# The gather of the second experts: slot numbers spread by TensorE products, rows in expert-major order

### Which function is being tuned?

```python
def _L1_ffn_ref(x, gate_w, w1, w2):            # x: layernorm of (64, 64, 128); e = 8
    k = int(EXPERT_CAPACITY * t / e)           # 2 * 64 / 8 = 16
    scores = jnp.einsum('ntd,ed->nte', x, gate_w)
    probs = jax.nn.softmax(scores, axis=-1)
    g, m = jax.lax.top_k(probs.transpose(0, 2, 1), k)      # (64, 8, 16): gains, chosen tokens
    batch_idx = jnp.arange(n)[:, None, None]
    xin = x[batch_idx, m]                                  # the gather
    h = jnp.einsum('nekd,edf->nekf', xin, w1)
    h = jax.nn.gelu(h, approximate=False)
    h = jnp.einsum('nekf,efd->nekd', h, w2)
    out = jnp.zeros((n, t, d), dtype=x.dtype).at[batch_idx, m].add(g[..., None] * h)
    return out
```

### What was edited?

`route1` no longer sends the slot numbers through memory for the comparison. It adds the token's batch offset (0 or 64, a new iota `batch_i`) to the found numbers and keeps them as `chosen`, in bfloat16, with one (tile, expert) per partition. In each round of the gather eight products, each with one column of the identity broadcast to 128 columns as weights, copy eight partitions of `chosen` to all partitions in a PSUM bank, and VectorE compares from there. Columns within a round now run by expert, then batch, then slot (before: batch, slot, expert), and a round takes tiles `r` and `16 + r` (before: `2r` and `2r + 1`). The layout of `XG` is as before. Two banks are used for the spread and six, in three pairs, for the gather (before: eight, in four pairs). The loop is unrolled. The copies of the numbers and gains that the scatter needs still go through memory.

```diff
 # route1
-        in_pair = a.sb("in_pair", [64, P], BF16)
-        T.sent, T.rest_loaded = a.sem("sent"), a.sem("rest_loaded")
+        batch_i = a.sb("batch_i", [P, 2, 2, CAP], I32)
+        batch_f = a.sb("batch_f", [P, 2 * 2 * CAP])
+        T.sent = a.sem("sent")
...
             @block.sync
-                sp.wait_ge(pair_ready, 1)
-                send(T.pair_dram, in_pair)
-                sp.wait_ge(T.sent, 4 * 16)
-                first = 4 * 4 * P
-                sp.dma_start(T.pair_row[:, 0:first], T.pair_dram[0:first].partition_broadcast(P)).then_inc(loaded, 16)
                 sp.wait_ge(cols_ready, 1)
                 send(T.eight_dram, T.in_eight)
                 send(T.gain_dram, T.gain)
-                sp.dma_start(T.pair_row[:, first:], T.pair_dram[first:].partition_broadcast(P)).then_inc(T.rest_loaded, 16)
-                sp.wait_ge(loaded, 16)
...
             @block.gpsimd
+                pool.iota(batch_i[:, :, :, :], pattern=[[0, 2], [SEQ, 2], [0, CAP]], base=0, channel_multiplier=0)\
+                    .then_inc(iotas, 1)
...
             @block.vector
-                dve.wait_ge(iotas, 2)
+                dve.wait_ge(iotas, 3)
+                chain(dve.tensor_copy(batch_f[:, :], batch_i[:, :, :, :].rearrange("p q b k -> p (q b k)")))
...
                 dve.sem_inc(found, 1)
+                dve.tensor_tensor(T.chosen[:, :], where_f[:, :, :].rearrange("p s k -> p (s k)"), batch_f[:, :], ALU.add)
 
                 dve.wait_ge(back, 1)
-                dve.tensor_scalar(in_pair[:, :], i_ps[:, :], b2[:, 0:1], None, ALU.add).then_inc(pair_ready, 1)
 # experts1
-        def gathered(v, h):
-
-            return bank[2 * v + h][:, :].rearrange("p (b k e) -> p b k e", b=4, e=E)
+        PAIRS = TILES // 2
+
+        def gathered(r, h):
+
+            return bank[2 * (r % 3) + h][:, :].rearrange("p (q e n) -> p q e n", q=2, e=E)
+
+        def columns(r, h):
+
+            return XG[h][:, :, :, :].rearrange("p e (q r b) k -> p r q e (b k)", q=2, r=PAIRS)[:, r]
...
             @block.tensor
-                def gather(r, v):
+                def spread(r):
+
+                    at_least(pe, picked, r - 1)
+                    for e in range(E):
+                        n = r * E + e
+                        last = pe.matmul(bank[6 + r % 2][:, e * 64:(e + 1) * 64], T.identB[:, n:n + 1].to_broadcast([P, P]),
+                                         T.chosen[:, :], start=True, stop=True)
+                    last.then_inc(spread_done, 1)
+
+                def gather(r):
                     pe.wait_ge(picked, r + 1)
-                    at_least(pe, g_high, r - 3)
-                    at_least(pe, g_low, r - 3)
+                    at_least(pe, g_high, r - 2)
+                    at_least(pe, g_low, r - 2)
+                    by_pair = pick[r % 4][:, :].rearrange("p (e q n) -> p q e n", e=E, q=2)
                     for h in range(2):
-                        for t in range(2):
-                            last = pe.matmul(bank[2 * v + h][:, t * 2 * P:(t + 1) * 2 * P],
-                                             T.XHL[:, ds(2 * r + t, 1), h, :].rearrange("p a d -> p (a d)"),
-                                             pick[v][:, t * 2 * P:(t + 1) * 2 * P], start=True, stop=True)
+                        for q in range(2):
+                            last = pe.matmul(gathered(r, h)[:, q, :, :], T.XHL[:, q * PAIRS + r, h, :], by_pair[:, q, :, :],
+                                             start=True, stop=True)
                     last.then_inc(g_done, 1)
-                gathers(pe, gather, 0)
+                spread(0)
+                for r in range(PAIRS):
+                    if r + 1 < PAIRS:
+                        spread(r + 1)
+                    gather(r)
...
             @block.scalar
-                def gather(r, v):
+                for r in range(PAIRS):
                     act.wait_ge(g_done, r + 1)
-                    act.copy(XG[0][:, :, ds(4 * r, 4), :].rearrange("p e b k -> p b k e"), gathered(v, 0)).then_inc(g_high, 1)
-                gathers(act, gather, 0)
+                    act.copy(columns(r, 0), gathered(r, 0)).then_inc(g_high, 1)
...
             @block.vector
-                def gather(r, v):
-                    if not isinstance(r, int) or r < TILES // 2:
-                        if isinstance(r, int) and r == 3:
-                            dve.wait_ge(T.rest_loaded, 16)
+                for r in range(PAIRS + 1):
+                    if r < PAIRS:
+                        dve.wait_ge(spread_done, r + 1)
                         at_least(dve, g_done, r - 3)
-                        dve.tensor_scalar(pick[v][:, :], T.pair_row[:, ds(r * 4 * P, 4 * P)], T.iotaP[:, 0:1], None,
-                                          ALU.is_equal).then_inc(picked, 1)
-                    if not isinstance(r, int) or r > 1:
-                        q = r - 2
-                        dve.wait_ge(g_done, q + 1)
-                        dve.tensor_copy(XG[1][:, :, ds(4 * q, 4), :].rearrange("p e b k -> p b k e"),
-                                        gathered((v - 2) % 4, 1)).then_inc(g_low, 1)
-                gathers(dve, gather, 2)
+                        dve.tensor_scalar(pick[r % 4][:, :], bank[6 + r % 2][:, :], T.iotaP[:, 0:1], None, ALU.is_equal)\
+                            .then_inc(picked, 1)
+                    if r > 0:
+                        dve.wait_ge(g_done, r)
+                        dve.tensor_copy(columns(r - 1, 1), gathered(r - 1, 1)).then_inc(g_low, 1)
```

More of the change, by code:

```diff
@@ L1564, in route1 @@
         v_ps = a.ps("v_ps", [64, P])
-        (shifted_ready, exp_ready, probs_ready, turned, step, found, back, cols_ready, loaded, iotas, pair_ready) = (
+        (shifted_ready, exp_ready, probs_ready, turned, step, found, back, cols_ready, iotas) = (
             a.sem(n) for n in ("shifted_ready", "exp_ready", "probs_ready", "turned", "step", "found", "back",
-                               "cols_ready", "loaded", "iotas", "pair_ready"))
+                               "cols_ready", "iotas"))
         with nc.Block() as block:
@@ L1667, in experts1 @@
         out_d = T.out.rearrange("b s d -> (b s) d").rearrange("(n p) d -> p n d", p=P)
-        (picked, g_done, g_high, g_low) = (a.sem(n) for n in ("picked", "g_done", "g_high", "g_low"))
+        (spread_done, picked, g_done, g_high, g_low) = (
+            a.sem(n) for n in ("spread_done", "picked", "g_done", "g_high", "g_low"))
         (h_done, gelu_ready, high, low, y_done, y_high, y_low) = (
@@ L1716, in _ @@
             def _(sp):
-                sp.wait_ge(T.sent, 12 * 16)
+                sp.wait_ge(T.sent, 8 * 16)
                 for d, dst in ((T.gain_dram, gain_col), (T.eight_dram, eight_col)):
@@ L1743, in step @@
                         if isinstance(s, int) and s == 0:
-                            pe.wait_ge(g_high, TILES // 2)
-                            pe.wait_ge(g_low, TILES // 2)
+                            pe.wait_ge(g_high, PAIRS)
+                            pe.wait_ge(g_low, PAIRS)
                         for c in range(C1):
@@ L1939, in build @@
         clear_semaphores(nc)
-        T.pair_row = a.sb("pair_row", [P, BATCH * CAP * E], BF16)
-        T.pair_dram = nc.dram_tensor("pair_dram", [BATCH * CAP * E], BF16, kind="Internal").ap()
+        T.chosen = a.sb("chosen", [P, 2 * 2 * CAP], BF16)
         T.eight_dram = nc.dram_tensor("eight_dram", [BATCH * CAP * E], F32, kind="Internal").ap()
```

### Where does the old version spend its time?

One profiled execution on the slowest core, in us unless ns is written; L12 is line 12 of the kernel. 1 busy time (PEld: TensorE's weight loads), 2 busy tenths in 40 slices (PEclk: granted clock), 3 DMA queues, 4 the chain that ended last, 5 costly groups with the idle time before them and its releaser, 6 DMA issues. The chain is left out here.

```text
span 850.0 us, 24247 instructions
## 1 busy us (share of the span) xinstructions
PE 661.9 (78%) x8082; PEld 568.2 (67%) x8097; DVE 623.4 (73%) x1731; ACT 531.0 (62%) x1064; POOL 363.2 (43%) x427
## 2 busy tenths in 40 slices
PE   5679999999859748999999950577848144999887
PEld 3358999999749647999999940355638011777665
DVE  7966777777676845888888843477656498899987
ACT  4756666777624766888888840343523198888853
POOL 6345555555453017888886007778226000000000
PEclk9989999999855987999999985887965555999989
DMA  8796779994043403333334111222000300000012
GB/s 205 101 129 113 113 109 110 110 110 57 0 115 89 133 14 81 102 92 95 104 89 64 34 54 49 71 60 69 22 1 0 103 3 1 1 0 0 0 33 68
DMA packets 78410, 57.46 MB, mean 68 GB/s; under 512 B 13824, under 2 KB 73632, under 8 KB 78208
## 3 DMA queue, kind: packets, MB, share of 16 engines
q1 hardware_dynamic: 71360, 42.65, 28.2%
q0 software_dynamic: 5824, 13.51, 6.5%
q10 hardware_dynamic: 1152, 0.33, 0.2%
HBM read 26.10 MB, written 9.39 MB: 42 GB/s over the span
## 5 line engine op out<-in xcount | busy, mean ns | idle before, releaser
L902 POOL DMA_INDIRECT part_xs<-rows_dram,part_source x78 | 82.5, 1058 | 67.8 <-DVEq L1148 45.5
L402 POOL TENSOR_TENSOR front_split<-front_probs,front_split 128x512 bf16<-128x512 f32 x64 | 72.9, 1158 | 82.0 <-ACT front_probs L661 82.0
L1393 POOL DMA_INDIRECT attend_rows<-ys_dram,build_slot x64 | 63.8, 997 | 63.2 <-POOLq L117 44.7
L1301 ACT ACTIVATE experts_gated<-experts_g_ps,build_gb 102x256 f32<-102x256 f32 x156 | 64.9, 466 | 26.1 <-PE experts_g_ps L1273 25.5
L1334 DVE SCALAR_TENSOR_TENSOR experts_z<-experts_u_ps,build_ub,experts_gated 102x256 f32<-102x256 f32 x156 | 67.6, 477 | 15.0 <-issue 8.0
L1285 PE MATMUL experts_y_ps<-part_WD,experts_hh 102*128 x936 | 63.9, 222 | 7.3 <-issue 5.2
L1273 PE MATMUL experts_g_ps<-experts_xt,part_WG 128*102 128x256 bf16 x468 | 65.4, 277 | 0.2 <-DVE experts_xt L1320 0.2
L1285 PEld LDWEIGHTS experts_y_ps<-part_WD,experts_hh 102*128 102x128 bf16 x936 | 56.9, 98 | 12.7 <-issue 9.6
L1273 PE MATMUL experts_u_ps<-experts_xt,part_WU 128*102 128x256 bf16 x468 | 64.6, 275 | 0.0
L1326 DVE TENSOR_TENSOR experts_hh<-experts_hidden,experts_hh 102x512 bf16<-102x512 f32 x78 | 58.5, 787 | 1.7 <-ACT experts_hidden L1310 1.4
L658 ACT ACTIVATE front_split<-front_st 128x512 bf16<-128x512 f32 x64 | 38.5, 601 | 28.9 <-PE front_st L522 28.9
(11 more groups left out here) (318 smaller groups left out, 1779.3 us busy)
## 6 DMA issues: line engine op xcount, KB each, us to landing
front_K<-front_k_planes SPq DMA_DIRECT2D x96, 128.0 KB, 4.6
front_Q<-front_q_planes SPq DMA_DIRECT2D x96, 64.0 KB, 4.3
ys_dram<-experts_ys SPq DMA_DIRECT2D x39, 128.0 KB
experts_w<-in_L_ffn_w_dram POOLq DMA_DIRECT2D x16, 256.0 KB, 3.5
front_scores<-in_ctx_dram SPq DMA_DIRECT2D x8, 256.0 KB, 5.3
build_X<-in_x_dram SPq DMA_DIRECT2D x8, 256.0 KB, 5.4
rows_dram<-build_XHL SPq DMA_DIRECT2D x8, 256.0 KB, 2.3
attend_cg<-build_ctxT SPq DMA_DIRECT2D x8, 256.0 KB, 2.3
```

What stands on the lines that cost most here:

```text
L402: pool.tensor_tensor(by_half(split[w][:, 1, :], part), by_bank(probs[:, part, :]), by_half(split[w][:, 0, :], part), ALU.subtract).then_in ...
L902: pool.indirect_dma_start(T.xs[q % AHEAD][:, s, :], None, T.rows_dram[:, :], bass.IndirectOffsetOnAxis(ap=T.source[:, b:b + 1].bitcast(U32 ...
L1301: last = act.activation(gated[j][:, c * ST:(c + 1) * ST], g_ps[j][0:R0, c * ST:(c + 1) * ST], ACT.Identity, bias=one(T.gb[:, ds(e, 1), j * ...
L1393: pool.indirect_dma_start(rows[g % 2][:, t, k, :], None, T.ys_dram[:, :], bass.IndirectOffsetOnAxis(ap=T.slot[:, k, g * G + t:g * G + t + ...
```

### How long did it take before?

| what | before |
|---|---|
| time, median of 3 runs (lowest to highest) | 852.5 us (851.67 to 853.88) |
| time of the profiled execution | 851.98 us |
| span of the profiled execution | 850.0 us |
| PE busy, share of the span | 661.9 us, 78% |
| DVE busy, share of the span | 623.4 us, 73% |
| 681 to 718 us: PE, DVE, ACT busy in these 37 us | 13.51, 36.39, 34.30 us |
| granted TensorE clock, 627 to 718 us | 0.50 |
| granted clock, 718 to 721 us; PE busy in these 3 us | 0.64; 3.00 us |
| granted clock, 721 to 800 us | 1.00 |
| idle before the gather's first pick (DVE; until block start, until the numbers landed) | 9.3, 1.7 us |

### What did the forecast say?

The prediction took the gather to be bound by evictions, not products. An earlier start and 16 rounds of about 25 us bring the experts forward 22 us, less 0.5 us of prologue: 831 us, range 824 to 841.

### What happened to the run time?

New time over old: 0.9696, so faster.

| | before | after |
|---|---|---|
| time, median (lowest to highest) | 852.09 us (851.6 to 853.88) | 827.17 us (824.08 to 827.71) |
| ratio, 95% interval | | 0.9696 (0.9668 to 0.9724) |
| span of the profiled execution | 850.0 us | 825.2 us |
| mean granted clock | 0.861 | 0.878 |

The kernel is 24.9 us faster, inside the range. Views of the lines of the kernel after that answer to the earlier trace rows: VectorE's comparison and eviction, ScalarE's eviction, and the gather's products.

What follows compares the result with a forecast made beforehand.

Steps and rivals of the forecast that it cites:

- The gather was bound by its evictions: Gather of the second experts: VectorE's evictions, 2.42 us each, 16 times, would fall near 0.59 us with runs of 32 neighbours.
- Expert-major rows: Gather: rows ordered by expert make the eviction's target runs of 32 neighbours, so an eviction takes near 0.59 us.
- The trip through memory: Before the gather: without the slot numbers' way through memory, the gather can start near 669.5 us instead of 674.8.
- The length of a round at half clock: Gather: 2.0 us a round, bound by TensorE, with 1.05 us for four gather products and 0.95 for eight added.
- The length of a round at full clock: Gather: 1.3 us a round, bound by VectorE, with eviction near 0.59 us and comparison about 0.6 us.
- The clock: TensorE's clock rises a few us into the gather; half clock throughout would start the experts at 704 us, not 696.
- The sum: Gather: 16 rounds take about 25 us, and the experts begin near 696 us instead of 717.9, 22 us less.
- The longer iota prologue: Start of the kernel: the longer iota code was put at a cost of 0.5 us.
- The way to slower: Gather: 64-byte runs evict as slowly as single elements, 16 rounds of 3.2 us, 856 us in all; slower 0.03.

### Why was the prediction right, and which terms were off?

The prediction was 831 us for a kernel that took 827.17 us (852.09 before). Its main mechanism was right. The forecast was 3.8 us too high; the step that it had wrong is the length of a round while TensorE's clock was at half.

*The gather was bound by its evictions: right, and this is the main cause of the outcome.* The forecast was that evictions writing runs of neighbours would take near 0.59 us in place of 2.42, 16 times on VectorE. The old ones wrote 2-byte elements 2 KB apart. With the kernel before changed in nothing but the order in which the evictions go over PSUM, expert by expert, so that they write runs of 64 neighbours, the eviction took 0.68 us and the kernel 829.37 and, side by side with the kernel after, 828.32 us. With the kernel after changed back in that order alone, the eviction took 2.40 us and the kernel 852.57 us, the time of before. The Trainium skill's page "Advanced Engine Details and Errata", section "SBUF Cachelines", says that SBUF works in lines of 16 bytes and that an access to another line each time pays a penalty. The trace agrees in kind: 2422 ns against 677 ns for the same 512 elements.

*"Expert-major rows" were credited with the fast evictions: only half the mechanism.* The rows' order in PSUM doesn't matter to the evictions. Those that read PSUM 32 bytes apart took 682 ns on VectorE, against 677 ns in order. What matters is the order of writing.

*The trip through memory: the start was right, its worth was not.* The forecast was that the gather would start 5.3 us earlier (669.5 in place of 674.8 us). Counted from the conversion of the found numbers it started 4.7 us earlier (6.5 in place of 11.2 us). But the prediction counted that as gain. With the old eviction order it was worth nothing: 852.57 us with the spread and the rest of the change, 852.75 us for the kernel before in the same session, since the rounds grew from 2.45 to 2.85 us. With the new one it was worth 1.3 us (827.05 against 828.32 us), which the intervals don't separate. The start is paid for by the comparison: out of PSUM in float32 it takes 0.74 us, out of SBUF in bfloat16 0.34 us. From its first comparison to the experts' first product the gather took 21.4 us with the spread and 18.5 us without it, and the latter includes a wait for the rest of the numbers until 682.2 us.

*The length of a round at half clock: wrong.* It was put at 2.0 us, bound by TensorE: 1.05 us for the four gather products and 0.95 us for the eight added ones. Measured were 1.28 us from round to round at a granted clock of 0.50. With the kernel before changed in the eviction order alone, four gather products took 0.90 us a round at half clock when they ran without a break, so the eight added ones cost about 0.4 us, an estimate from these two rounds (1.28 less 0.90). VectorE was as full as TensorE: in the 2.40 us from 675.6 us, VectorE was busy for 2.39 and TensorE for 2.40 us.

*The length of a round at full clock: right, but by two errors that cancel, so by luck in part.* Forecast were 0.59 us for the eviction, 0.6 us for the comparison (no row was given for it) and 1.3 us for the round. Measured were 0.68, 0.74 and 1.26 us. The instructions' records overlap, by 0.16 us a round here, and by 0.47 us before, where a round was 2.45 us and not 2.42 + 0.49. Starts give the round; durations don't.

*The clock: right that it rises, but little hung on it.* It was forecast to rise a few us into the gather, and the time with half clock throughout was put at 8 us more for the gather (704 us for the experts' start in place of 696). With rounds of 1.28 us at half clock against 1.26 at full, 16 of them differ by 0.3 us, an estimate from these two. The granted clock was 0.50 from 673.1 to 678 us, 0.89 in the next two, and 1.00 from 680 us, after TensorE had been busy for 4.47 of 4.90 us. With the kernel after's evictions made to go slot by slot again it stayed near half, at 0.54 from 676 to 716 us, although the same products were there: TensorE was busy for 19.0 of these 40 us.

*The sum: the term that was mis-sized is the length of the gather.* Its 16 rounds were put at about 25 us; at its full-clock price of 1.3 us they would have been 20.8 us, so some 4 us were set aside for half clock and the start. From the first comparison to the end of the last eviction they took 21.0 us (673.7 to 694.7 us). The experts began at 695.1 us, as forecast (696), but in an execution whose routing began 3.2 us later than in the one it was reckoned from. Counted from the conversion of the numbers the gain is 26.4 us (54.3 less 27.9), where 22 was forecast. Less than that, 24.9 us, reached the measured time; the stages before the conversion and after the experts' first product vary from one execution to the next (in two profiles of the kernel after, the latter took 130.1 and 133.2 us). The longer iota prologue was put at 0.5 us; from the tile iota to the conversion it is 36.1 us before and 36.5 after.

*The way to slower, runs of 64 bytes that evict as slowly as single elements:* they didn't, at 677 ns. Its price of 3.2 us a round and 856 us was too high as well: with the kernel after made to evict slowly again a round took 2.85 us and the kernel 852.57 us.

### What carries over to other kernels?

When an eviction also reorders, choose its order of going so that it writes contiguous runs, and let the out-of-order side be the read from PSUM; here that three-line edit was worth nearly all of the change (828.32 us with it alone, 827.05 us with everything, 852.75 us before). Before a gain is credited to a transfer that is taken off the path, ask what the stage behind it is paced by: the gather started 4.7 us earlier, and with slow evictions nothing of it reached the end. Read the length of a round from start to start, because the records of neighbouring instructions overlap: 2.42 and 0.49 us made a round of 2.45 us.

### What was not expected of the hardware?

- Both engines pay for the same writes: 512 two-byte elements 2 KB apart took 2404 ns on VectorE and 2434 ns on ScalarE (4.7 and 4.8 ns an element), against 677 and 585 ns in runs of 32 elements. Writing at the same time is not the reason: in the kernel before ScalarE was done with its evictions at 714.3 us, and VectorE's last eviction, begun at 714.8 us, was no shorter (the shortest of all 16 took 2407 ns). The Trainium skill's page "Vector Engine (DVE) Microarchitecture Reference", section "Measured stream behaviour on trn2", gives 1.71 ns a column where 4-byte words are written 4 KB apart one by one. That is another operation and another jump; the 2-byte elements here took 2.7 times as long each. For them the measurement decides, and 4-byte elements were not run.
- The comparison's record is longer behind a slow eviction, but the comparison adds no more time there. The records were 0.88 us behind slow and 0.74 us behind fast evictions when it read PSUM, 0.49 and 0.34 us when it read SBUF. Yet a round was longer than its eviction by 0.45 us (slow) and 0.58 us (fast) with PSUM, and by 0.03 and 0.18 us with SBUF.
- Evictions that read PSUM 32 bytes apart ran at the pace of those that read it in order (682 against 677 ns on VectorE, 585 against 585 ns on ScalarE).
